# First attention: the casts and the subtractions of a step's transposed probabilities over both banks in one operation each

### What is the reference?

```python
B, L, D = x.shape
proj = x @ W_qkv
q, k, v = jnp.split(proj, (NQ * HD, (NQ + NKV) * HD), axis=-1)
...
attn = jnp.einsum('bqhmd,bkhd->bhmqk', q, k) * sm_scale
...
mask = (q_pos >= k_pos) & (q_pos < k_pos + SW)
attn = jnp.where(mask, -jnp.inf, attn)
sink = jnp.broadcast_to(s[:, :, :, None, None], attn.shape[:-1] + (1,))
w = jax.nn.softmax(jnp.concatenate([attn, sink], axis=-1), axis=-1)[..., :-1]
out = jnp.einsum('bhmqk,bkhd->bqhmd', w, v).reshape(B, L, NQ * HD)
return out @ W_out
```

### Which lines change?

ScalarE waits for both banks of a step's transposes and casts them in one operation; VectorE waits for that cast and subtracts both banks in one operation. Each raises its semaphore by two, and the waits of TensorE are as before.

```diff
-                        for i in range(2):
-                            act.wait_ge(t_ready, 2 * j + 1 + i)
-                            nc.scalar.copy(pT[0][:, i, :], s.T[:, i, :]).then_inc(t_hi, 1)
+                        act.wait_ge(t_ready, 2 * j + 2)
+                        nc.scalar.copy(pT[0][:], s.T[:]).then_inc(t_hi, 2)
...
-                        for i in range(2):
-                            dve.wait_ge(t_hi, 2 * (STEPS * u + st - 3) + 1 + i)
-                            nc.vector.tensor_tensor(pT[1][:, i, :], s.T[:, i, :], pT[0][:, i, :].bitcast(F32),
-                                                    ALU.subtract).then_inc(t_lo, 1)
+                        dve.wait_ge(t_hi, 2 * (STEPS * u + st - 3) + 2)
+                        nc.vector.tensor_tensor(pT[1][:], s.T[:], pT[0][:].bitcast(F32), ALU.subtract).then_inc(t_lo, 2)
```

### Where does the old version spend its time?

The page is one execution under the profiler, slowest core; times in us unless marked ns, Lnnn a source line. Parts: engine busy times, 40 slices in busy tenths (PEclk is TensorE's granted clock), DMA queues, the critical chain, the costliest instruction groups (busy, mean ns, idle before and its releaser), DMA issues. The chain is left out here.

```text
span 2678.2 us, 37510 instructions
## 1 busy us (share of the span) xinstructions
PE 2465.7 (92%) x12364; PEld 1913.1 (71%) x12364; DVE 1972.1 (74%) x3273; ACT 1567.1 (59%) x3725; POOL 1271.9 (47%) x1109
## 2 busy tenths in 40 slices
PE   4899999999999999999968899996899997899997
PEld 3677777777777777777756677775777786687886
DVE  2888889888888888888867778875677666434544
ACT  2777777777777777777753333332676664532331
POOL 2777777767767777677652201001121120345443
PEclk7999999999999999999998999997999999899999
DMA  3222222222222222222222222212332330200000
GB/s 113 64 52 60 68 54 70 51 57 64 60 64 56 61 63 64 56 52 72 56 86 88 79 65 67 64 51 82 71 78 52 69 72 20 72 18 16 16 1 32
DMA packets 109899, 157.79 MB, mean 59 GB/s; under 512 B 15120, under 2 KB 55568, under 8 KB 109200
## 3 DMA queue, kind: packets, MB, share of 16 engines
q1 hardware_dynamic: 109712, 155.47, 21.6%
HBM read 59.86 MB, written 19.01 MB: 29 GB/s over the span
## 5 line engine op out<-in xcount | busy, mean ns | idle before, releaser
L832 DVE TENSOR_TENSOR b_pT_lo<-T,b_pT_hi 128x512 fp32r<-128x512 f32 x512 | 329.1, 684 | 66.3 <-ACT b_pT_hi L707 63.8
L783 DVE TENSOR_REDUCE b_mx<-S 128x2 f32<-128x1024 f32 x256 | 312.2, 1219 | 63.6 <-PE S L438 63.6
L676 ACT ACTIVATE b_probs<-S,b_nm 128x512 f32<-128x512 f32 x512 | 351.0, 699 | 0.0
L707 ACT CAST b_pT_hi<-T 128x512 fp32r<-128x512 f32 x512 | 274.3, 587 | 41.1 <-PE T L452 38.0
L452 PE MATMUL T<-ident,b_probs 128*128 128x128 f32 x2048 | 270.3, 275 | 21.3 <-ACT b_probs L676 18.5
L452 PEld LDWEIGHTS T<-ident,b_probs 128*128 128x128 f32 x2048 | 235.5, 141 | 74.7 <-ACT b_probs L676 48.8
L469 PE MATMUL O<-b_pT_hi,b_v 128*128 128x512 f32 x512 | 214.8, 419 | 14.6 <-DVE b_pT_lo L832 13.2
L504 POOL TENSOR_TENSOR b_rope_x<-b_rope_x,b_cos 128x512 f32<-128x512 f32 (+1 forms) x98 | 162.9, 1662 | 128.0 <-DVE b_rope_s L811 127.9
L469 PE MATMUL O<-b_pT_lo,b_v 128*128 128x512 f32 x512 | 201.6, 394 | 0.0
L438 PE MATMUL S<-b_kl,b_qs 128*128 128x512 f32 x512 | 181.8, 436 | 0.0
L329 PE MATMUL M<-xT_hi,b_wq_hi 128*128 128x512 f32 x392 | 163.8, 418 | 15.0 <-POOL b_wq_lo L555 11.8
(11 more groups left out here) (255 smaller groups left out, 7170.9 us busy)
## 6 DMA issues: line engine op xcount, KB each, us to landing
b_qs<-b_rope_h SPq DMA_DIRECT2D x130, 128.0 KB, 2.3
b_qs<-b_rope_l SPq DMA_DIRECT2D x130, 128.0 KB, 2.3
d_q_raw<-in_w_ternary SPq DMA_DIRECT2D x96, 128.0 KB, 2.2
b_idx<-in_idx SPq DMA_DIRECT2D x33, 260.0 KB, 2.7
b_kh<-b_rope_h SPq DMA_DIRECT2D x66, 128.0 KB, 2.3
b_kl<-b_rope_l SPq DMA_DIRECT2D x66, 128.0 KB, 2.3
w<-b_wsel SPq DMA_DIRECT2D x32, 260.0 KB, 2.0
e_kh<-e_hi SPq DMA_DIRECT2D x64, 128.0 KB, 2.4
```

The lines of the kernel that those rows point to most:

```text
L676: last = nc.scalar.activation(probs[:, h % 2, t, :], s.S[:, 2 * ((st - 1) % 2) + i, :], ACT.Exp, bias=nm[:, h % 2, t:t + 1], scale=SCALE, ...
L707: nc.scalar.copy(pT[0][:, i, :], s.T[:, i, :]).then_inc(t_hi, 1)
L783: nc.vector.reduce_max(mx[:, st % 2, :], s.S[:, 2 * (st % 2):2 * (st % 2) + 2, :], AX.X).then_inc(mx_done, 1)
L832: nc.vector.tensor_tensor(pT[1][:, i, :], s.T[:, i, :], pT[0][:, i, :].bitcast(F32), ALU.subtract).then_inc(t_lo, 1)
```

### How fast was the old version?

| what | us |
|---|---|
| median of 3 runs | 2679.62 (2678.33 to 2682.93) |
| time of the profiled execution | 2679.94 |
| its span in the trace | 2678.2 |
| TensorE (PE) busy | 2465.7 (92%) |
| VectorE (DVE) busy | 1972.1 (74%) |
| ScalarE (ACT) busy | 1567.1 (59%) |
| GpSimd (POOL) busy | 1271.9 (47%) |

### What happened to the run time?

The kernel now needs 2.6% more time.

| | us |
|---|---|
| before, median of 4 runs on the chips of this comparison | 2680.32 (2678.33 to 2682.93) |
| after, median of 4 runs | 2750.49 (2744.23 to 2753.03) |
| ratio after / before, 95% interval | 1.0258 (1.0238 to 1.0277) |
| the profiled execution of after / its span | 2753.03 / 2751.2 |

What follows compares the result with a forecast made beforehand. The prediction took TensorE to set the pace in the first attention, busy 194.7 of every 200 us. A net loss of about 0.8 us a unit over 31 full units, 25 us, on 2679.6 gave 2705 us, range 2687 to 2730.

Steps and rivals of the forecast that it cites:

- Little work is removed: Casts and subtractions: the wide cast takes about as long as two halves; VectorE may save some 0.05 us a step.
- the tight steps: Steps at 727 to 735 us of the profile, where the later subtraction delays the next transposes by about 1.0 us.
- the wait for the exponentials: TensorE's transposes waiting for exponentials, 40.8 us in all; the wait at 739.44 was to take back 0.2 us.
- In five of the eight steps the delay is hidden: In five of a unit's eight steps subtractions end before the values are due, so the added latency was expected to cost nothing.
- the two waits that the prediction said the change touches: TensorE in the first attention: value matmuls waiting for the subtraction, 26.8 us, and transposes for the exponentials, 40.8 us.
- Four value matmuls stand behind the whole subtraction: All four wait for the whole subtraction; in a tight step the next transposes start near 735.3 instead of 734.33.
- The strongest way to another side: Waits for exponentials and POOL's rotation absorb all delay, VectorE's shorter loop saves 5 us: 2675 us; no chance of its own.

### Why was the prediction wrong?

The prediction was 2705 us, from 0.8 us lost in each of 31 units; the measured time is 2750.49, outside the range of 2687 to 2730, though the direction was right.

**The main cause.** The wide operations take no longer, but the subtraction of a step ends later (by 0.93 us in the seventh step, step 6, counted from the start of the step's transposes), because it waits for the whole cast and the cast for both banks of transposes. TensorE pays for that in two places of every unit: 0.91 us in steps 2 to 5, where its value matmuls wait for the subtraction, and 1.12 us in steps 6 and 7, where it waits for bank M, which VectorE frees by an addition that stands behind the subtraction in its order. Mean time of a unit: 41.04 us before, 43.07 after, and 31 x 2.03 = 63 of the 70 us.

- *Little work is removed.* Right. Two casts back to back took 1.07 us and the wide one takes 1.01; two subtractions took 1.29 and the wide one takes 1.22. VectorE was busy 175.5 and ScalarE 152.5 of 200 us, so less work on them is no time gained by itself.
- *In the tight steps the subtraction ends 0.7 us later and the next transposes start 1.0 us later; the wait for the exponentials takes 0.2 back; net 0.8.* Right in mechanism and nearly in size: in step 3 the subtraction ends 0.69 us later and the transposes after it start 1.22 later (0.31 of it from step 2, of which the prediction let little last), steps 4 and 5 give 0.31 back, net 0.91. With steps 2, 3 and 4 split again the kernel took 2723.73 us beside 2682.53 for the kernel before, and their lengths were those of before within 0.01 us.
- *In five of the eight steps the delay is hidden, because subtractions end before the values are due.* This is the step that failed. It asked only when the values need the subtraction, and not what else stands behind it in VectorE's order. In steps 6 and 7 that is the addition of bank M to x, which lets TensorE write the next product into M. In step 6 TensorE's load behind that addition had no room: it started 0.05 us after the addition's end, and that is the time of the hand-over, the same as where the load had waited 1.03 us. The subtraction now ends 3.48 instead of 2.55 us after the transposes start, the load starts 0.94 us later, and the step grew from 5.66 to 6.54 us. In step 7 the transposes into M waited for an addition before the change already: 21.5 us in 29 waits stood in TensorE's list for the kernel before, beside the two waits that the prediction said the change touches. They wait 26.9 us now, and step 7 grew from 5.31 to 5.55. With steps 6 and 7 split again the kernel took 2717.03 us beside 2682.91, and both steps had their old length within 0.01 us. With the addition put ahead of the wide subtraction step 6 was back at 5.66 us although its subtraction ended later still, and the kernel took 2731.20 us; only 21 us came back, as the value matmuls of step 7 then waited for the still later subtraction.
- *Four value matmuls stand behind the whole subtraction, where two used to run under it.* True, but alone it is worth little: with only this wait made coarser in the kernel before it took 2689.31 us beside 2682.91. With the cast alone made wide, and the values still waiting bank by bank, it took 2736.96 beside 2682.53. So most of the loss needs the late start of the subtraction.
- *The strongest way to another side, that other waits absorb the delay.* The wait for the exponentials did absorb 0.31 us in steps 4 and 5, and vanished from TensorE's waits between 200 and 1380 us; in steps 6 and 7 next to nothing was absorbed.

The Trainium skill, "Perfetto Trace Analysis", section "Optimizing Scalar/DVE Operations", says that grouping into larger operations can help "if the engine is saturated", and that "If Scalar/Vector aren't saturated, but are causing bubbles on other engines, breaking up instructions may allow work to be completed sooner". The traces agree: VectorE was busy 175.5 of 200 us and TensorE 194.7, and grouping took TensorE down to 184.2; breaking up the operations of steps 2 to 4 alone, or of steps 6 and 7 alone, took 2750 us down to 2723.73 and 2717.03.

The other 7 us are not all the change's. The profiled executions differ by 73.0 us. Of that 3.0 lie ahead of the first attention's first transposes, where the programs are the same and whose start varies from 73.35 to 78.29 us over the traces; 0.8 in the first unit; and 5.6 in the last steps of the first attention and behind it. There TensorE waited 2.49 and 2.58 us for the wide subtractions and then ran at a granted clock of 0.50 from 1448.5 to 1455.2 us, where the kernel before, after waits of 0.96 and 1.66 us, kept 1.00. How much of these 5.6 us is the clock, and how much the waits, stays open.

### What carries over to other kernels?

Here, fusing two operations on an engine that is not the limit saved some 0.06 us and delayed the end of the first half by the length of the second. Before doing it, follow everything that stands behind the fused operation in its engine's order, not only the readers of its output, above all what frees a buffer for the engine that is the limit. A consumer that shows no wait in the profile may have no slack either: compare the gap between its producer's end and its own start with the same gap where it certainly waited. Here both were 0.05 us, so there was none.

### What did the runs show of the hardware?

One operation over two banks of accumulators ran a little faster than two, on both engines: 1010 ns against 1.07 us for the cast and 1224 ns against 1.29 us for the subtraction, so one operation less saves about 0.06 us on either. The Trainium skill, "Perfetto Trace Analysis", section "Optimizing Scalar/DVE Operations", has about 51 ns for ScalarE and about 125 ns for VectorE as overhead of an operation on PSUM, the memory of these banks; ScalarE comes near, and for VectorE the subtraction here, which also reads SBUF, saved about half of that.

TensorE's load started 0.05 us after the end of the VectorE operation that released it, the mean over units 2 to 29 in each of the eight traces.

TensorE's granted clock fell to 0.50 after it had been busy 3.42 of 8.50 us (1440.0 to 1448.5 in the changed kernel), and its eight transposes then took 1.91 us instead of 1.04. In the kernel before it had been busy 4.06 of 7.00 us at the same place, and the clock stayed at 1.00.
